# Moving the normalisation of a layer norm from ScalarE to GpSimd in a four-layer transformer kernel

**Trace summary.** How to read it: one execution, slowest core, us unless ns; L and a number is a source line. 1 busy time by engine, 2 the same in 40 slices (tenths; PEclk the granted TensorE clock), 3 DMA queues, 4 the chain that set the end, 5 groups by cost and what they waited for, 6 DMA issues and landing times. The chain is left out here.

```text
span 2107.3 us, 32323 instructions
## 1 busy us (share of the span) xinstructions
PE 1848.9 (88%) x9842; PEld 923.8 (44%) x9842; DVE 1426.0 (68%) x4237; ACT 1329.7 (63%) x2609; POOL 736.7 (35%) x882
## 2 busy tenths in 40 slices
PE   5487899889998899889998899979998899988986
PEld 3354344434543455434544345434554345322423
DVE  2246777667786777767776676866876777778642
ACT  1744656676758666685657766596666866456554
POOL 2242243233443344333532344332532334312313
PEclk9787799999999999999999999999999999999998
DMA  3006011310232111211123111311123102323000
GB/s 105 0 23 128 1 31 40 78 22 14 41 106 46 32 31 63 69 31 31 41 83 69 31 23 48 91 31 31 31 78 74 28 14 41 96 36 60 2 21 20
DMA packets 64345, 97.25 MB, mean 46 GB/s; under 512 B 15655, under 2 KB 58029, under 8 KB 58030
## 3 DMA queue, kind: packets, MB, share of 16 engines
q1 hardware_dynamic: 64174, 95.20, 20.1%
HBM read 61.09 MB, written 33.55 MB: 45 GB/s over the span
## 5 line engine op out<-in xcount | busy, mean ns | idle before, releaser
L876 ACT ACTIVATE pt<-exp_bank 128x512 f32<-128x512 f32 (+1 forms) x1216 | 698.6, 582 | 515.6 <-PE exp_bank L843 511.5
L892 DVE CUSTOM_DVE_ANT_0 max_bank<-max_bank,mask 128x128 f32<-128x128 f32 (+3 forms) x1024 | 501.1, 501 | 386.9 <-PE max_bank L832 372.0
L832 PE MATMUL max_bank<-ks,qs 96*128 96x512 bf16 (+3 forms) x1536 | 521.5, 345 | 78.7 <-DVE piece_max L895 40.0
L843 PE MATMUL exp_bank<-qs,ks 98*128 98x512 bf16 (+3 forms) x1536 | 510.3, 339 | 38.9 <-ACT pt L876 36.2
L895 DVE TENSOR_REDUCE piece_max<-max_bank 128x1 f32<-128x512 f32 x512 | 344.0, 686 | 93.0 <-PE max_bank L832 89.3
L860 PE MATMUL o_bank<-pt,v 128*17 128x512 f32 (+3 forms) x3072 | 335.5, 510 | 15.5 <-POOL pt L914 12.7
L832 PEld LDWEIGHTS max_bank<-ks,qs 96*128 96x128 bf16 x1536 | 151.0, 99 | 377.0 <-DVE piece_max L892 140.0
L914 POOL TENSOR_SCALAR_AFFINE_SELECT pt<-pt 128x512 f32<-128x512 f32 x256 | 171.9, 672 | 405.0 <-ACT pt L876 403.7
L843 PEld LDWEIGHTS exp_bank<-qs,ks 98*128 98x128 bf16 x1536 | 152.3, 100 | 244.4 <-ACT pt L876 122.5
L565 PE MATMUL side<-vp,p 128*128 128x260 f32 x576 | 173.6, 427 | 34.7 <-ACT p L494 27.1
L374 ACT ACTIVATE xh<-xs,shift,rstd 128x256 f32<-128x256 f32 x256 | 149.8, 595 | 59.4 <-POOL shift L363 59.4
(11 more groups left out here) (96 smaller groups left out, 2298.2 us busy)
## 6 DMA issues: line engine op xcount, KB each, us to landing
parts_dram<-parts SPq DMA_DIRECT2D x64, 384.0 KB, 2.6
qs<-parts_dram SPq DMA_DIRECT2D x192, 128.0 KB, 7.1
ks<-parts_dram SPq DMA_DIRECT2D x32, 384.0 KB, 4.7
xs<-in_L_attn_a_x_dram SPq DMA_DIRECT2D x16, 512.0 KB, 4.4
ks<-parts_dram SPq DMA_DIRECT2D x32, 256.0 KB, 5.4
out_dram<-xs SPq DMA_DIRECT2D x16, 512.0 KB, 2.9
ks<-parts_dram SPq DMA_DIRECT2D x32, 128.0 KB, 5.8
qs<-neg_maxT SPq DMA_DIRECT2D x64, 8.0 KB, 1.9
```

The source lines that it names most:

```text
L832: pe.matmul(max_bank[u % MAX_BANKS][:, 0:k1 - k0], qs[r][0:KROWS, j, P * tile:P * (tile + 1)], ks[r][0:KROWS, j, k0:k1], start=True, stop= ...
L843: mm = pe.matmul(exp_bank[k % EXP_BANKS][:, (q1 - q0) * slot:(q1 - q0) * (slot + 1)], ks[r][:, j, P * kt:P * (kt + 1)], qs[r][:, j, q0:q1] ...
L876: act.activation(pt[:, e % 2, j + 1 - heads:j + 1, 0:w], exp_bank[k % EXP_BANKS][:, 0:heads * w].rearrange("p (j n) -> p j n", j=heads), A ...
L892: dve.tensor_tensor_reduce(scores, scores, mask[:, HALF - w:HALF], 1.0, LOWEST, ALU.add, ALU.max, piece_max[:, j, m:m + 1]).then_inc(max_f ...
```

**Timings so far.**

| | before |
|---|---|
| device time, median of 3 runs | 2114.06 us (2109.01 to 2122.13) |
| time of the profiled execution | 2109.01 us |
| its span in the profile | 2107.3 us |
| TensorE matmul (PE) busy | 88% of the span |
| VectorE (DVE) busy | 68% |
| ScalarE (ACT) busy | 63% |
| GpSimd (POOL) busy | 35% |
| mean granted TensorE clock | 0.945 of full speed |
| PE busy from 500 to 1000 us | 461.15 of 500 us, clock 0.98 |

**Reference program.**

```python
def _layernorm(x, axis=-1, eps=1e-05):
    m = jnp.mean(x, axis=axis, keepdims=True)
    v = jnp.var(x, axis=axis, keepdims=True)
    return (x - m) / jnp.sqrt(v + eps)
...
x = x + attn_a(_layernorm(x))  # causal, scores = -distance of 3-d positions / 4, one map for 16 heads
x = x + ffn(_layernorm(x))     # sigmoid(xr @ W_r.T) * (relu(xk @ W_k.T)**2 @ W_v.T); xr, xk mix x with the token before
x = x + attn_b(_layernorm(x))  # causal softmax attention, 16 heads of 16
x = x + ffn(_layernorm(x))
```

**Patch.** The four scale-and-bias activations of each half leave ScalarE. GpSimd computes `(x - mean) * rstd` itself with a two-operation `tensor_scalar` for each tile, straight behind its power operation. The small product `shift` on GpSimd and the small negation `neg_mean` on VectorE are gone, with their semaphore. The wait for the transposes of the half before (`tr_full`), which protects `xh`, now stands on GpSimd.

```diff
             dve.wait_ge(ln_step, base + 2)
-            dve.tensor_scalar(neg_mean[:, r, :], mv[:, r, :, 0], -1.0, None, ALU.mult).then_inc(ln_step, 1)
             dve.tensor_scalar(var_eps[:, r, :], mv[:, r, :, 1], EPS, None, ALU.add).then_inc(ln_step, 1)
 
-        def pool_deviation(at, s, n, h):
+        def pool_normalise(at, s, n, h):
             pool, q = nc.gpsimd, LN_AT[s, n, h]
             r, src = q % 2, xs[n % X_BUFFERS]
             yield at(6)
-            pool.wait_ge(ln_step, 4 * q + 4)
+            pool.wait_ge(ln_step, 3 * q + 3)
             pool.tensor_tensor(rstd[:, r, :], var_eps[:, r, :], minus_half[:, :], ALU.pow).then_inc(rstd_ready, 1)
             pool.wait_ge(rstd_ready, q + 1)
-            pool.tensor_tensor(shift[:, r, :], neg_mean[:, r, :], rstd[:, r, :], ALU.mult).then_inc(shift_ready, 1)
-
-        def act_normalise(at, s, n, h):
-            act, q = nc.scalar, LN_AT[s, n, h]
-            r, src = q % 2, xs[n % X_BUFFERS]
+            if q > 0:
+                pool.wait_ge(tr_full, 2 * q)
             for t in range(TPH):
                 yield at(7 + t)
-                if t == 0:
-                    act.wait_ge(shift_ready, q + 1)
-                    if q > 0:
-                        act.wait_ge(tr_full, 2 * q)
-                act.activation(xh[:, t, :], src[:, TPH * h + t, :], ACT.Identity, bias=shift[:, r, t:t + 1],
-                               scale=rstd[:, r, t:t + 1]).then_inc(xh_ready, 1)
+                pool.tensor_scalar(xh[:, t, :], src[:, TPH * h + t, :], mv[:, r, t, 0:1], rstd[:, r, t:t + 1],
+                                   ALU.subtract, ALU.mult).then_inc(xh_ready, 1)
```

More of the change, by code:

```diff
@@ L233, in bass_hybrid @@
         rstd = sb("rstd", [P, 2, TPH])
-        neg_mean = sb("neg_mean", [P, 2, TPH])
-        shift = sb("shift", [P, 2, TPH])
         minus_half = sb("minus_half", [P, TPH])
@@ L315, in bass_hybrid @@
         third_ready = sem("third_ready")
-        shift_ready = sem("shift_ready")
         rows_of_ones = sem("rows_of_ones")
@@ L330, in dve_statistics @@
             r, src = q % 2, xs[n % X_BUFFERS]
-            base = 4 * q
+            base = 3 * q
             for t in range(TPH):
@@ L1065, in stage @@
                 body = {"att1": [pool_att1(at, n)], "proj3": [pool_proj3(at, n)]}.get(s, []) if h == 0 else []
-                return [pool_deviation(at, s, n, h)] + ([pool_ffn(at, s, n, h)] if s in ("ffn2", "ffn4") else body)
+                return [pool_normalise(at, s, n, h)] + ([pool_ffn(at, s, n, h)] if s in ("ffn2", "ffn4") else body)
             pool.wait_ge(rows_of_ones, STACKS)
@@ L1075, in stage @@
                 body = {"att1": [act_att1(at, n)], "proj3": [act_proj3(at, n)]}.get(s, []) if h == 0 else []
-                return [act_normalise(at, s, n, h), act_transposed(at, s, n, h)] + ([act_ffn(at, s, n, h)] if s in ("ffn2", "ffn4") else body)
+                return [act_transposed(at, s, n, h)] + ([act_ffn(at, s, n, h)] if s in ("ffn2", "ffn4") else body)
             act.preload_act_table_set("natural_log_exp_and_others")
```

**Predicted.** TensorE, busy 461 of 500 us, was taken as the bound. Waits for exponentials 8 us less, for normalised tiles 5 less, for masking selects 5 more: 8 us less, from 2114 to about 2106 us, range 2085 to 2138 us.

**Outcome.** The edit cost 1.2% of the run time.

The changed kernel takes 2143.05 us (median; 2138.61 to 2144.87), the kernel before 2117.36 us (2109.01 to 2122.13) beside it, medians of four runs each: the ratio is 1.0118, with a 95% interval from 1.0096 to 1.0141, so 25.7 us more. (The 2114.06 us of the table before is the median of the first three of these four runs.)

A forecast was written before the change was run, and what follows sets the result against it.

The forecast's parts named there:

- strongest way to a slower kernel: GpSimd's operation costs 769 ns or more, tiles come late, half a microsecond lost at each of 64 halves: about 2140 us.
- the price of the operation: GpSimd's one-input operation on 128x256: estimated 450 ns from the selects, 115 us in all, bounded above by 769 ns.
- a gain of 5 us from a shorter chain of normalised tiles: TensorE's 21.5 us of waits for normalised tiles, mostly at start and end, should shrink by about 5 us.
- almost none of ScalarE's 150 us lies on the path: Of 150 us taken off ScalarE, TensorE wins only part of its waits: about 8 of 36 us for exponentials.
- the masking selects would suffer: Selects queue behind normalisations on GpSimd; TensorE's 12.7 us of waits for them should grow by about 5 us.

**Why the kernel became slower, and the prediction missed.**

The prediction was 2106 us with a range from 2085 to 2138 us; the measured 2143.05 us lie above it, on the other side of the time before. The range ended just below the 2140 us that the prediction itself gave for its strongest way to a slower kernel.

**The main cause is the length of GpSimd's operation where a layer norm is the only chain that runs.** A scale-and-bias activation of 128x256 took 0.59 us on ScalarE and four in a row 2.07 us; the two-operation `tensor_scalar` takes 1.22 us on GpSimd and four in a row 4.83 us. With only the ten halves ahead of the third layer's attention and at the very end put on GpSimd, 40 of the 256 operations, the kernel took 2136.2 us, 18.9 us above the kernel before. With only those ten put back on ScalarE the median was 2117.7 us against 2117.3 us. In the trace of the change 14.8 us are lost before the first exponential score matmul of the third layer and 4.2 us behind the last: 19.0 of the 25.7 us. The rest goes with a lower granted clock in the middle, told below.

**The step that failed is the price of the operation.** The prediction took 450 ns, from the masking selects (672 ns on 512 columns, 297 ns on 128), with 769 ns, the two-input addition, as the upper bound. It measured 1220 ns median. Neither a select nor an addition prices a `tensor_scalar` with a scalar for each partition: even with one multiplication alone it took 926 ns, and the kernel, with the mean not subtracted, then took 2132.3 us. The sum therefore had a gain of 5 us from a shorter chain of normalised tiles where there was a loss: TensorE's waits for the tiles grew by 27 us, from 21.5 to 48.3 us.

The Trainium skill, page "GPSIMD Engine Reference", section "4.1 Engine selection", says that one-input elementwise work on GpSimd is roughly line-rate. For `tensor_scalar` this case's traces do not agree: 1220 ns on 256 columns is far more than the 769 ns of the addition with two inputs. It was measured on 256 columns alone, so how much of it is a fixed cost and how much grows with the columns is open.

**That almost none of ScalarE's 150 us lies on the path was right.** TensorE's waits for the exponentials fell by 3.9 us, where 8 were forecast. TensorE is busy for 461 of 500 us in the steady middle, and 115 us less on ScalarE moved nothing much.

**That the masking selects would suffer was too dark.** Their wait went from 12.7 to 13.0 us, not up by 5. With the whole load of 256 such operations put on GpSimd, working on constants, while ScalarE still made the tiles, the kernel took 2116.8 us, ratio 1.0001, with VectorE as busy as before (1425.1 and 1426.0 us). In the trace of that run 9.0 us are lost at the ends all the same, 3.6 at the start and 5.4 at the end, by work that stands behind the added operations in GpSimd's queue. Its median does not show them, which is not explained; so of the 19.0 us at the ends of the changed kernel a few may be the queue's and not the tile's.

**The way to a slower kernel was named but priced and placed badly.** The prediction spread half a microsecond over each of 64 halves. The runs show the middle's 54 halves nearly free. There ScalarE did its four tiles between exponentials, so that they took 4.7 us from first to last (median) and not 2.07; on GpSimd they take 6.7 us, and counted from the start of the power operation the tiles are ready after 8.0 us where it was 7.4. TensorE waits for them at one place in nearly every batch element, 8.6 us over seven times. The loss is concentrated in the halves at the start that stand on the only chain. There the transposes of the first half start 2.3 us later than in the kernel before, those of the third 4.8, and those of the fifth, sixth and seventh 8.1, 10.8 and 14.2 us. Five times the 2.76 us more for four tiles is 13.8 us (an estimate), near that. In the sixth the power operation, now behind the tiles of the half before it, has a share. That the rival's 2140 us came within 3 us of the measured time is luck: it took 769 ns for an operation of 1220 ns and put the loss in 64 halves where ten made three quarters of it.

**The clock took a part, and it is no effect of GpSimd's work in the middle.** The granted clock is a mean of full speed, 2.4 GHz, and half of it. Between the first and the last exponential score matmul, with the same 9213 matmuls, the kernels ran as follows: stretch in us, its length, busy time of TensorE, its weight loads, VectorE, ScalarE and GpSimd, granted clock, DMA share, GB/s. In this order: the kernel before; the one with the added load; the changed kernel; GpSimd on the ends alone; GpSimd on the middle alone.

```profile
234.90:2064.70 1829.80, 1671.33 (x9213) 809.29 (x9213) 1306.89 (x3895) 1205.21 (x2375) 649.15 (x779) 0.97 0.20 45
238.50:2065.90 1827.40, 1670.54 (x9212) 810.82 (x9213) 1305.76 (x3895) 1205.02 (x2375) 916.19 (x998) 0.97 0.20 45
249.70:2095.10 1845.40, 1683.09 (x9212) 812.20 (x9213) 1302.82 (x3840) 1108.91 (x2155) 899.80 (x944) 0.96 0.21 45
247.20:2090.40 1843.20, 1684.78 (x9212) 817.03 (x9213) 1307.50 (x3894) 1205.47 (x2371) 653.96 (x782) 0.96 0.21 45
233.60:2080.70 1847.10, 1687.71 (x9213) 812.06 (x9213) 1303.38 (x3841) 1111.52 (x2159) 896.21 (x941) 0.96 0.20 45
```

Of the 15.6 us that the changed kernel is longer there, 12 are TensorE's same matmuls, run at the lower clock. The kernel in which ScalarE normalises the whole middle has the same loss, so it is neither the crowding of GpSimd nor the seven waits. And the kernel before differs from itself: over 19 runs it ran from 2105.28 us at a mean clock of 0.946 to 2124.89 us at 0.936. Its profiled execution, 2109 us, is one of its fastest, 8 us under the median, so about 8 of the 34.6 us between the spans belong to that pair of executions. In the medians the ends' 19.0 us leave 6.7 us for the middle. The changed kernel was the slower-clocked one as a rule, 0.932 to 0.941 over 21 runs with 0.935 in the median, against 0.936 to 0.946 and 0.941. With the ends alone on GpSimd it was 0.930 to 0.937 in all four runs; with the ends on ScalarE six runs of ten had 0.940 to 0.944 and four 0.934 to 0.937, and those four took 2124.9 to 2131.1 us where the six took 2115.5 to 2118.5. A longer start may make the lower clock more frequent; what brings it is not shown.

**What to carry to other kernels.**

Work that an engine does off the critical path can still be on it at the ends: price a change first in the stretches where one chain runs alone, by the duration of one instruction times the number in series, and only then by shares of busy time. Before work moves to GpSimd, find a row of that very instruction form; the price taken from the selects, 450 ns, was too low by a factor of 2.7, and the addition taken as an upper bound was passed by one of 1.6. Compare a pair of traces at marks inside them, and hold a difference of the middle against a third kernel that has the middle unchanged, before it is put down to the change. To tell a late result from a loaded queue, leave the result where it was and add the same instructions on constants.

**What the runs showed of the hardware.**

GpSimd's `tensor_scalar` with per-partition scalars on 128x256 float32 took 1.22 us with two operations and 0.93 us with one, so the second operation with its scalar costs 0.29 us. The two-input addition took 0.77 us, or 0.73 us in the other place of that size. Four scale-and-bias activations of 128x256 in a row took 2.07 us on ScalarE, one each 0.49 us or so, though each is recorded as 0.59 us. The additions of 128, 384 and 512 columns in the first layer took 455, 997 and 1269 ns, which is 2.1 ns for each column more; the Trainium skill, page "GPSIMD Engine Reference", section "3.1 Elementwise — side-by-side cycle accounting", states about 2.6 cycles an element for two inputs, which at the 1.2 GHz it reckons with is an estimate of 2.2 ns, and by that the trace agrees.
